# Four transformer blocks on one core: each engine skips a wait whose count it has already waited for, and probabilities share a semaphore with ACT's other results

## The chip, the cores and the metric

The kernel runs on one core of a Trainium2 chip. The metric is device time in microseconds of one execution. Three runs of the kernel before took 1000.65, 1001.06 and 1001.94 us; the median is 1001.06 us.

## The reference, cut to what matters

The input `x` and the context are 64 sequences of 64 tokens with 128 features. Four blocks follow one another, with eight attentions in all (numbered 0 to 7 in the kernel):

```python
# L0: causal attention, attention to the context, MLP (16 heads of 8; keys beyond a counted length are masked)
x1 = layernorm(x + mha(x, x, causal=True));  x2 = layernorm(x1 + mha(x1, context))
x  = layernorm(x2 + mlp(x2))
# L1: pre-norm attention to the normed context, silu MLP of width 512
# L2: pre-norm causal attention, attention to the context, relu MLP of width 512
# L3: three layers of 4 heads of 32, key and query masks, each:
enc = layernorm(q + softmax(mask(Q @ K.T / sqrt(32))) @ V * query_mask)
enc = leaky_relu(enc @ Wff + bff) + enc
```

Nothing of this mathematics changes.

## The kernel before, in words

The 64 sequences are taken as two groups (0 and 1) of four streams (0 to 3) of eight sequences. Every step of every attention is a small piece of work on one engine: TensorE (PE) projects, transposes, forms scores and multiplies probabilities with values; ScalarE (ACT) moves results out of PSUM and takes exponentials; VectorE (DVE) takes row maxima, norms and masks; GpSimd (POOL) finishes the norms. What each engine does, in which order, is written out by hand in the table `ORDER`: an entry such as `0.1.2 pk@4` means group 0, attention 1, stream 2, step `pk` (key projection), into PSUM bank 4. `walk` (L632) issues the steps of one engine in that order. No planner runs; the order is the same before and after the change.

Engines tell each other of finished work through semaphores that only count up. `Signal.mark` (L406) adds one to a semaphore when an instruction ends and notes the count that stands for that event; `Signal.at` (L411) gives semaphore and count to wait for. ACT counts most of its results on `operand` and the exponentials (the probabilities, L1053) on `probs`; DVE counts on `vec`, POOL on `pool`, PE's finished banks on `filled0` to `filled7`, and the values of an even quarter on `spent`. Since an engine works in order, a count reached on ACT's semaphore says that all earlier ones of it were reached too.

Before a PE step come two kinds of waits. One is for its operand, for example `pe.wait_ge(*operand.at("x", ...))`. The other is for room in PSUM: `Banks.take` (L435) looks up who read the bank's last content and waits for each of these readers' counts (L440). The program is built twice, the first time to learn all counts, so that a wait may name an event that is issued later in the text.

Lines that matter: L440 (wait for room), L707 (transposes), L720 (projections from feature-major operands), L826 (values' projection), L850 and L860 (small matmuls of one pass that spread masks and maxima), L953 and L958 (scores with mask terms), L967 to L977 (probabilities times values), L991 (transposing values back), L1018 (ACT's moves out of PSUM), L1050 (ACT's wait for a free slot of probabilities), L1371 to L1408 (DVE's masks and maxima).

Of the kernel before, what the change touches and what calls it, by code (L numbers as in the profile page):

```python
# [419 lines left out]

class Banks:
# [59 lines left out]
def network(nc, x, ctx_in, weights, columns, rows, const32, const16, out, known):  # L481
# [5 lines left out]
    with ExitStack() as ctx:  # L487
# [48 lines left out]
        O = Y  # L536
# [60 lines left out]
        probs = sig("probs")  # L597
# [42 lines left out]
        with nc.Block() as block:  # L640
# [41 lines left out]
            def _(pe):  # L682
                held, places = {}, []

                def fill(n, width, rows_, columns_, *uses):

                    loaded(pool, "warm")
                    held.update(zip(uses, banks.take(pe, places, width, *uses), strict=True))
# [10 lines left out]
                def room(*use):  # L699

                    return held.pop(use) if use in held else banks.take(pe, places, 1, use)[0]
# [22 lines left out]
                def loaded(signal, *event):  # L724

                    if signal.name not in loads:
                        loads.add(signal.name)
                        pe.wait_ge(*signal.at(*event, ago=section.group))

                def step(name, a, s):  # L730
# [21 lines left out]
                    if name == "ctx":  # L752
                        pe.wait_ge(*c_in[s].at())
                        turn(C[s], use)
                    elif name == "x":
                        if a == 0:
                            pe.wait_ge(*c32_in.at(ago=section.group))
                            pe.wait_ge(*x_in[s].at())
                        elif a in (3, 5):
                            pe.wait_ge(*vec.at("wo" if a == 3 else "down", a, s))  # L760
                        else:
                            pe.wait_ge(*pool.at("enc", a, s))
                        turn(X[s] if a else Xin[s], use)
                    elif name == "x1":
                        pe.wait_ge(*(vec if a == 8 and section.group == GROUPS - 1 else pool).at("x1", a, s))
                        turn(X[s], use)
                    elif name == "q":
                        pe.wait_ge(*vec.at("q", a, s))
                        turn(Y[s], use)
                    elif name == "kv":  # L770
                        pe.wait_ge(*vec.at("kv", a, s))
                        turn(Y2[s], use)
                    elif name == "fc1":
                        pe.wait_ge(*operand.at("x1", a, s))
                        feature_major(xf[s], "fc1", use)
                    elif name == "fc2":
                        pe.wait_ge(*operand.at("fc1", a, s))
                        token_major(hid[s][:, 2, :], "fc2", use)
                    elif name == "o":
                        pe.wait_ge(*vec.at("O", a - 1, s, 1))  # L780
                        turn(O[s], use)
                    elif name == "wo":
                        pe.wait_ge(*operand.at("o", a, s))
                        token_major(of[s], f"wo{a - 1}", use)
                    elif name[:2] == "up":
                        pe.wait_ge(*operand.at("x" if a == 3 else "q", a, s))
                        feature_major(xf[s], f"u{a - 1}_{name[2]}", use)
                    elif name == "down":
                        pe.wait_ge(*(vec if a == 3 else operand).at("up3", a, s))
# [6 lines left out]
                    elif name == "ff":  # L796
                        pe.wait_ge(*operand.at("x1", a, s))
# [8 lines left out]
                    elif name == "pk":  # L806
                        pe.wait_ge(*operand.at(*kv_event(a, s)))
                        feature_major(kv_of(a, s), f"wk{a}", use)
                    elif name == "pq":
                        pe.wait_ge(*operand.at(q_step(a), a, s))  # L810
                        feature_major(xf[s], f"wq{a}", use)
                    elif name == "pv":

                        src, pairs = kv_of(a, s), PAIRS[a]
                        pe.wait_ge(*operand.at(*kv_event(a, s)))
# [14 lines left out]
                    elif name == "first":  # L830

                        pe.wait_ge(*vec.at("qf", a, s))
                        pe.wait_ge(*operand.at("Kpar", a, s))
# [7 lines left out]
                    elif name == "length":  # L841
                        pe.wait_ge(*vec.at("nz", a, s))
# [3 lines left out]
                    elif name == "ksum":  # L846

                        pe.wait_ge(*vec.at("kz", a, s))
# [3 lines left out]
                    elif name in ("maskrow", "maxrow"):  # L852
                        pe.wait_ge(*vec.at("lm" if name == "maskrow" else "nm", a, s))
# [8 lines left out]
                    elif name == "A0":  # L862
                        if KEYMASK[a]:
                            pe.wait_ge(*vec.at("lrow", a, s))
                        banked = score_banks("A", a, s, 0)
                        pe.wait_ge(*operand.later(("Kpar", a, s), ("qpair1" if PAIRS[a] == 8 else "qpair0", a, s)))
# [6 lines left out]
                    elif name == "B0":  # L873
                        if KEYMASK[a]:
                            pe.wait_ge(*vec.later(("mrow", a, s), ("kms", a, s)))
                        else:
                            pe.wait_ge(*vec.at("mrow", a, s))
# [61 lines left out]
                def score_banks(kind, a, s, half):  # L939
# [3 lines left out]
                    return early + banks.take(pe, places[len(early):], 2, *uses[len(early):])  # L943
# [40 lines left out]
                def turn_values(a, s, half):  # L984

                    pe.wait_ge(*operand.at(f"t{half}", a, s))
# [7 lines left out]
                def values_wide(a, s, half):  # L994
                    if half == 0:
                        pe.wait_ge(*probs.at(a, s, 0))
                        pe.wait_ge(*operand.at("V", a, s))
# [17 lines left out]
            def _(act):  # L1015
                def move(dst, src, use, *event, f=ACT.Copy, **kw):

                    act.wait_ge(*banks.ready(*use))  # L1018
# [4 lines left out]
                def loaded(signal, *event):  # L1023

                    if signal.name not in loads:
                        loads.add(signal.name)
                        act.wait_ge(*signal.at(*event, ago=section.group))
# [3 lines left out]
                def step(name, a, s):  # L1031
# [9 lines left out]
                    if name == "pv" and a == 0 and section.group == 0:  # L1041
                        act.wait_ge(*pool.at("zero", s))
# [3 lines left out]
                    if name[0] == "e":  # L1046
                        v = int(name[1])
                        act.wait_ge(*banks.ready("B", a, s, v))
                        if place in held:
                            act.wait_ge(*emptied(*held[place]))  # L1050
# [4 lines left out]
                                       ).then_inc(*banks.drain(("B", a, s, v), probs, a, s, v))  # L1055
# [4 lines left out]
                    elif name == "ctx":  # L1060
                        act.wait_ge(*vec.at("kv", 2, s))
                        act.wait_ge(*vec.at("kz", 5, s))
# [13 lines left out]
                    elif name[:2] == "up" and a == 3:  # L1076
                        c = int(name[2])
                        if c >= 2:
                            act.wait_ge(*vec.at(f"up{c - 2}", a, s))
# [40 lines left out]
                act.wait_ge(*pool.at("warm"))  # L1120
# [4 lines left out]
            def _(dve):  # L1125
                def moments(src, *tag, made=None):

                    for j in range(NT):
                        if made:
                            dve.wait_ge(*vec.at(*made, j))  # L1130
                        dve.bn_stats(stats[lane(tag)][:, j, :], src[:, j, :]).then_inc(*vec.mark("stats", *tag, j))  # L1131
                    for j in range(NT):
                        dve.wait_ge(*vec.at("stats", *tag, j))
                        dve.bn_aggr(mv[lane(tag)][:, j, :], stats[lane(tag)][:, j, :]).then_inc(*vec.mark("mv", *tag))  # L1134

                def norm(dst, src, *tag):

                    s = tag[-1]
                    dve.wait_ge(*pool.at("rstd", *tag))
# [8 lines left out]
                def norm_affine(name, *tag):  # L1148
# [3 lines left out]
                    dve.wait_ge(*vec.at("mv", *tag))  # L1152
# [4 lines left out]
                    if final(a):  # L1157
                        dve.wait_ge(*vec.at("scaled", *tag))
                        dve.wait_ge(*pool.at("rstd", *tag))
# [12 lines left out]
                def present(a, s, op, absolute):  # L1172
# [3 lines left out]
                    dve.wait_ge(*vec.at("am", a, s))  # L1176
                    dve.tensor_scalar(qm[s][:], am[s][:], 0.0, None, ALU.not_equal).then_inc(*vec.mark("qm", a, s))

                def outputs(a, s, half):
# [16 lines left out]
                    if a == 0 and half == 0 and section.group:  # L1196
                        dve.wait_ge(*pool.at("enc", 8, s, ago=1))
                    dve.wait_ge(*banks.ready(*use))
                    dve.reciprocal(by_head(rd), t[:, :, :, dh]).then_inc(*vec.mark("rd", a, s, half))  # L1199
                    dve.wait_ge(*vec.at("rd", a, s, half))  # L1200
# [10 lines left out]
                    if QUERYMASK[a]:  # L1211
# [3 lines left out]
                        dve.wait_ge(*vec.at("rq", a, s, half))  # L1215
# [5 lines left out]
                def split_biases():  # L1221

                    dve.wait_ge(*c32_in.at())
                    dve.wait_ge(*cols_in.at())
                    i = COLUMNS.index("u2_b0")
                    dve.tensor_scalar(half[:], cols[:, i:i + 4], 0.5, None, ALU.mult).then_inc(*vec.mark("half"))
                    dve.wait_ge(*split_in.at())
                    dve.wait_ge(*pool.at("blank split"))
# [3 lines left out]
                    for k in range(n):  # L1232
                        sum_ = split[0:3, 2 * k:2 * k + 2, :].rearrange("p n c -> p (n c)")
                        dve.tensor_copy(part[k][0], whole[k]).then_inc(*vec.mark("part", k, 0))
                        dve.wait_ge(*vec.at("part", k, 0))
                        dve.tensor_tensor(rest[k], whole[k], part[k][0], ALU.subtract).then_inc(*vec.mark("rest", k))
                        dve.wait_ge(*vec.at("rest", k))
                        dve.tensor_copy(part[k][1], rest[k]).then_inc(*vec.mark("part", k, 1))
                        dve.wait_ge(*vec.at("part", k, 1))
# [3 lines left out]
                        dve.wait_ge(*vec.at("high", k))  # L1243
                        dve.scalar_tensor_tensor(out=sum_, in0=part[k][1], scalar=K32("ident")[0:3, 1:2], in1=sum_,
                                                 op0=ALU.mult, op1=ALU.add).then_inc(*vec.mark("middle", k))
                        dve.wait_ge(*vec.at("middle", k))
# [5 lines left out]
                def loaded(signal, *event):  # L1252

                    if (signal.name, *event) not in loads:
                        loads.add((signal.name, *event))
                        dve.wait_ge(*signal.at(*event, ago=section.group))

                def step(name, a, s):
# [7 lines left out]
                    if name == "qm":  # L1266
                        if a == 0:
                            dve.wait_ge(*x_in[s].at())
                            present(a, s, ALU.max, True)
                            dve.wait_ge(*vec.at("qm", a, s))  # L1270
                            dve.tensor_copy(m0[s][:], qm[s][:]).then_inc(*vec.mark("m0", s))
                        elif a == 1:
                            dve.wait_ge(*pool.at("x1", a, s))
# [270 lines left out]
```

## Time and profile before

| | |
|---|---|
| median of three runs | 1001.06 us |
| the profiled execution | 1002.01 us, of which the span from first to last instruction is 1000.0 us |
| PE busy | 904.4 us, 18602 passes (a float32 matmul that is no transpose takes two) |
| weight loads (PEld) busy | 657.6 us |
| DVE busy | 780.6 us, 2202 instructions |
| ACT busy | 606.3 us, 889 instructions |
| POOL busy | 321.4 us, 389 instructions |
| mean granted TensorE clock | 0.985 of full speed |

### The profile page before, as it was taken

To read this page: it belongs to the slowest core of one execution; us is meant where nothing else is said; L and a number is where in the kernel's file an instruction comes from. 1 tells how busy PE (TensorE), PEld (TensorE's weight loads), DVE (VectorE), ACT (ScalarE), POOL (GpSimd) and SP (SyncE) were. 2 spreads that over 40 slices of the span, in tenths; PEclk is the share of its full clock that TensorE was granted. 3 is DMA by queue.
4 is the path that set the end of the run, shared out by engine and by line. 5 is a ranking of instruction groups with operands and counts; after the bars stand their busy time and mean duration, and the time that the engine had idled before them with its cause. 6 is when DMAs were issued, how large, how long until landed. Compare 5 with 4: busy or idle time off the path is not lost.

```text
span 1000.0 us, 42125 instructions
## 1 busy us (share of the span) xinstructions
PE 904.4 (90%) x18602; PEld 657.6 (66%) x18602; DVE 780.6 (78%) x2202; ACT 606.3 (61%) x890; POOL 321.4 (32%) x389
## 2 busy tenths in 40 slices
PE   8788898799998999989899889979999989998886
PEld 4466666477676776666666666756767676766654
DVE  4799999985668575888779998987776675578787
ACT  5356776567867655445565575747777766444542
POOL 4023344520111123455642322634111111246543
PEclk9899999999999999999999998989999999999999
DMA  8000000000000000000000000000000000000001
GB/s 274 2 24 21 7 3 3 1 2 4 2 3 3 3 13 12 24 3 3 13 24 14 3 3 3 4 2 2 4 2 3 3 4 2 3 2 3 2 3 44
DMA packets 13733, 13.69 MB, mean 14 GB/s; under 512 B 617, under 2 KB 13170, under 8 KB 13298
## 3 DMA queue, kind: packets, MB, share of 16 engines
q1 hardware_dynamic: 13554, 11.00, 3.5%
q8 instruction: 149, 2.44, 1.0%
q14 instruction: 30, 0.25, 0.1%
HBM read 8.91 MB, written 2.10 MB: 11 GB/s over the span
## 4 chain that ended last, share of the span: by engine, by line
PE 28%; DVE 19%; POOL 4%; ACT 3%; issue 2%; POOLq 0%; ACTq 0%
PE pair L720 6%; DVE mx L1408 4%; PE pair L958 3%; PE pair L793 3%; PE pair L977 3%; PE pair L707 2%; PE pair L953 2%; DVE stats L1131 2%; PE pair L826 2%; DVE Y L1205 2%; DVE X L1286 2%; PE pair L991 1%; DVE Y L1154 1%; PE pair L714 1%; ACT PT L1053 1%
## 5 line engine op out<-in xcount | busy, mean ns | idle before, releaser
L1053 ACT ACTIVATE PT<-pair 128x1024 f32<-128x1024 f32 x184 | 184.5, 1025 | 120.4 <-PE pair L958 85.9
L1408 DVE TENSOR_REDUCE mx<-pair 128x16 f32<-128x1024 f32 x184 | 218.8, 1216 | 45.4 <-PE pair L958 37.7
L720 PE MATMUL pair<-xf,W_all 128*128 128x512 f32 x336 | 175.0, 621 | 4.4 <-ACT xf L1019 2.5
L1435 POOL TENSOR_SCALAR ve<-mv 128x4 f32<-128x4 f32 x64 | 17.0, 265 | 434.0 <-DVE mv L1134 433.9
L958 PEld LDWEIGHTS pair<-KQ 32*128 32x128 f32 (+1 forms) x3840 | 108.4, 158 | 24.3 <-issue 3.9
L958 PE MATMUL pair<-KQ 32*128 32x128 f32 (+1 forms) x3840 | 119.9, 255 | 4.0 <-DVE Y L1154 1.2
L1019 ACT ACTIVATE KQ<-pair,c 128x512 f32<-128x512 f32 x160 | 101.3, 689 | 32.0 <-PE pair L720 31.5
L1019 ACT ACTIVATE KQ<-pair,cols 128x512 f32<-128x512 f32 x120 | 81.2, 691 | 43.0 <-PE pair L720 42.8
L1019 ACT ACTIVATE V<-pair 64x512 f32<-64x512 f32 x128 | 79.4, 621 | 39.7 <-PE pair L826 37.9
L977 PE MATMUL pair<-PT,V 128*32 128x64 f32 x5120 | 93.8, 222 | 6.6 <-ACT PT L1053 3.0
L977 PEld LDWEIGHTS pair<-PT,V 128*32 128x32 f32 x5120 | 78.1, 111 | 29.9 <-issue 13.4
L1019 ACT ACTIVATE xf<-pair 128x512 f32<-128x512 f32 x80 | 47.4, 596 | 52.5 <-PE pair L707 52.1
L720 PEld LDWEIGHTS pair<-xf,W_all 128*128 128x128 f32 x336 | 53.6, 191 | 34.3 <-issue 14.2
L1131 DVE BATCH_NORM_STATS2 stats<-X 128x6 f32<-128x128 f32 x320 | 69.7, 280 | 2.2
L1019 ACT ACTIVATE T<-pair 128x512 f32<-128x512 f32 x80 | 47.9, 599 | 38.3 <-PE pair L977 37.8
L1437 POOL TENSOR_TENSOR rstd<-ve,expo 128x4 f32<-128x4 f32 x64 | 67.1, 1049 | 5.3
L1332 DVE SCALAR_TENSOR_TENSOR X<-pair,X 128x512 f32<-128x512 f32 x40 | 27.5, 687 | 48.0 <-PE pair L714 27.1
L1199 DVE RECIPROCAL rd<-pair 128x32 f32<-128x32 f32 (+1 forms) x128 | 37.6, 294 | 33.5 <-PE pair L991 19.8
L793 PEld LDWEIGHTS pair<-W_all,KQ 128*128 128x128 f32 x512 | 59.9, 195 | 4.7 <-issue 1.5
L793 PE MATMUL pair<-W_all,KQ 128*128 128x128 f32 x512 | 62.0, 280 | 0.3 <-ACT V L1019 0.2
L1459 POOL TENSOR_TENSOR X<-X,row 128x512 f32<-128x512 f32 x44 | 57.6, 1309 | 3.4
L707 PE MATMUL pair<-c,X 128*128 128x128 f32 x288 | 46.0, 283 | 13.0 <-POOL X L1459 7.3
(126 smaller groups left out, 1689.8 us busy)
## 6 DMA issues: line engine op xcount, KB each, us to landing
W_all<-weights SPq DMA_DIRECT2D x1, 2880.0 KB, 13.9
Xin<-x SPq DMA_DIRECT2D x8, 256.0 KB, 2.9
C<-ctx SPq DMA_DIRECT2D x8, 256.0 KB, 4.0
out<-X SPq DMA_DIRECT2D x8, 256.0 KB, 2.5
row<-rows SPq DMA_DIRECT2D x1, 1024.0 KB, 7.3
c<-const SPq DMA_DIRECT2D x1, 390.0 KB, 5.7
W_all<-weights SPq DMA_DIRECT2D x1, 192.0 KB, 3.0
c<-const SPq DMA_DIRECT2D x1, 93.0 KB, 2.0
```

The lines of the kernel that those rows point to most:

```text
L707: mm = pe.transpose(t[:, 128 * j:128 * j + 128], src[:, j, :], K32("ident"))
L720: pe.matmul(t[:, 0:TOK], W(name), src[:], start=True, stop=True).then_inc(*banks.full(*use))
L793: mm = pe.matmul(t[:, 128 * j:128 * j + 128], hid[s][:, c, 128 * j:128 * j + 128], W(f"d{a - 1}_{c}"), start=c == 0, stop=c == 3)
L958: last[u] = pe.matmul(banked[u // 2][:, at:at + 2 * S], stationary[rows_, seq].rearrange("p r t -> p (r t)"), moving[rows_, seq].rearrange ...
L977: mm = pe.matmul(outputs[s, v // 2][32 * c:32 * c + WIDE, at:at + S], V8_padded[s][:, first:first + WIDE], p[:, c // 2, b, c % 2, :], star ...
L1019: act.activation(dst, src, f, **kw).then_inc(*banks.drain(use, operand, *event))
L1053: act.activation(PT[:, place, :], banks.of("B", a, s, v)[:], ACT.Exp, scale=float((D // (2 * PAIRS[a])) ** -0.5)).then_inc(*banks.drain((" ...
L1131: dve.bn_stats(stats[lane(tag)][:, j, :], src[:, j, :]).then_inc(*vec.mark("stats", *tag, j))
L1199: dve.reciprocal(by_head(rd), t[:, :, :, dh]).then_inc(*vec.mark("rd", a, s, half))
L1408: dve.tensor_reduce(dst, banks.of("A", a, s, v)[:].rearrange("p (u m t) -> p u m t", u=2, t=S), AX.X, ALU.max).then_inc(*banks.drain(("A", ...
L1437: g_.tensor_tensor(rstd[i][:], ve[i][:], expo[:, 0, :], ALU.pow).then_inc(*pool.mark("rstd", *tag))
L1459: g_.tensor_tensor(X[s][:], X[s][:], rowb(name + "_b").unsqueeze(1).broadcast_to((P, NT, 128)), ALU.add).then_inc(*pool.mark(*tag))
```

## The change

A class `Once` stands between an engine's program and its waits. It keeps, for each semaphore, the highest count this engine has waited for, and sends a wait only for a higher one. PE, ACT, DVE and POOL each get one, and every wait of theirs goes through it (SP's stay as they are). The semaphore `probs` is dropped: the exponentials count on `operand`.

```diff
+class Once:
+    def __init__(self, engine):
+        self.engine, self.passed = engine, {}
+
+    def wait_ge(self, sem, count):
+        if self.passed.get(sem.num, 0) < count:
+            self.passed[sem.num] = count
+            self.engine.wait_ge(sem, count)
...
-    def take(self, pe, places, width, *uses):
+    def take(self, once, places, width, *uses):
...
         for sem, count in due.items():
-            pe.wait_ge(self.sems[sem], count)
+            once.wait_ge(self.sems[sem], count)
...
-        probs = sig("probs")
...
             def _(pe):
+                once = Once(pe)
...
                     elif name == "pk":
-                        pe.wait_ge(*operand.at(*kv_event(a, s)))
+                        once.wait_ge(*operand.at(*kv_event(a, s)))
...
                 def values(a, s, v):
-                    pe.wait_ge(*probs.at(a, s, v))
+                    once.wait_ge(*operand.at("probs", a, s, v))
                     if v == 0:
-                        pe.wait_ge(*operand.at("V", a, s))
+                        once.wait_ge(*operand.at("V", a, s))
...
             def _(act):
+                once = Once(act)
                 def move(dst, src, use, *event, f=ACT.Copy, **kw):
-                    act.wait_ge(*banks.ready(*use))
+                    once.wait_ge(*banks.ready(*use))
...
-                                       ).then_inc(*banks.drain(("B", a, s, v), probs, a, s, v))
+                                       ).then_inc(*banks.drain(("B", a, s, v), operand, "probs", a, s, v))
```

All other waits of PE, ACT, DVE and POOL change in the same way, from `engine.wait_ge` to `once.wait_ge`. No instruction that computes or moves data, no buffer and no order changes.

## Rows read from the trace of the kernel before

**Rows 1.** The page: busy time by engine, and the chain by engine.
```profile
PE 904.4 (90%) x18602; PEld 657.6 (66%) x18602; DVE 780.6 (78%) x2202; ACT 606.3 (61%) x890; POOL 321.4 (32%) x389
...
PE 28%; DVE 19%; POOL 4%; ACT 3%; issue 2%; POOLq 0%; ACTq 0%
```
**Rows 2.** The waits of PE: who, for whom, us in total, times, longest.
```profile
PE pair L953 <- DVE mx L1408: 9.3, 13, 2.8
```
**Rows 3.** Helpers by line: count, ns least/median/most, first and last start in us.
```profile
L440 PEldq EVENT_SEMAPHORE  x965: 51/51/3388, 7.1 to 991.7; - x193
...
L866 PEldq EVENT_SEMAPHORE  x64: 51/51/1464, 18.3 to 971.3; - x64
...
L1050 ACTq EVENT_SEMAPHORE  x181: 17/17/17, 48.5 to 976.6; - x181
...
L1018 ACTq EVENT_SEMAPHORE  x31: 17/17/38, 5.4 to 750.9; - x31
...
L1331 DVEq EVENT_SEMAPHORE  x24: 21/21/21, 186.9 to 880.2; - x24
```
**Rows 4.** The chain of waits, long handovers to PE: start us, us, what.
```profile
480.31 0.14 issue
480.44 0.32 PE pair L860 x2
...
647.76 0.14 issue
647.90 0.56 PE pair L860 x4
...
929.29 0.14 issue
929.43 1.10 PE pair L720 x2
```
**Rows 5.** The chain of waits, short handovers to PE and one to ACT.
```profile
442.84 0.05 issue
442.89 0.18 PE pair L850
...
682.90 0.02 issue
682.92 1.27 ACT KQ L1019 x2
...
993.62 0.05 issue
993.67 0.39 PE pair L799
```
**Rows 6.** PE and its loads in time: start us, us, line, what, idle before.
```profile
152.48 0.34 PEld L826 LDWEIGHTS pair<-W_all,kf 128*64 128x64 f32 x8 [0.18 <-issue]
...
907.60 0.50 PE L803 MATMUL pair<-W_all,xf 128*128 128x128 f32 x3
907.93 0.17 PE L850 MATMUL pair<-kz,c 128*128 128x8 bf16 x1
907.96 0.19 PE L860 MATMUL pair<-c,nm 128*128 128x64 bf16 x1
908.07 0.67 PE L720 MATMUL pair<-xf,W_all 128*128 128x512 f32 x1
```
**Rows 7.** The chain of waits, places where PE itself is the chain.
```profile
652.29 1.72 PE pair L720 x4
...
692.37 0.03 PE pair L860
```
**Rows 8.** Stretches: us, busy by engine (count), granted clock, DMA share, GB/s.
```profile
658.81:662.22 3.41, 1.75 (x34) 1.14 (x31) 3.38 (x5) 0.60 (x1) 0.00 (x0) 1.00 0.00 0
...
607.60:614.43 6.83, 6.83 (x102) 5.23 (x92) 5.37 (x11) 1.86 (x3) 0.00 (x0) 0.50 0.01 2
...
662.22:665.63 3.41, 3.41 (x34) 1.80 (x29) 3.37 (x14) 1.02 (x1) 0.00 (x0) 0.50 0.02 5
```

More of the change, by code:

```diff
@@ L687, in fill @@
                     loaded(pool, "warm")
-                    held.update(zip(uses, banks.take(pe, places, width, *uses), strict=True))
+                    held.update(zip(uses, banks.take(once, places, width, *uses), strict=True))
                     for _ in range(n):
@@ L699, in room @@
                 def room(*use):
-                    return held.pop(use) if use in held else banks.take(pe, places, 1, use)[0]
+                    return held.pop(use) if use in held else banks.take(once, places, 1, use)[0]
                 def turn(src, use):
@@ L727, in loaded @@
                         loads.add(signal.name)
-                        pe.wait_ge(*signal.at(*event, ago=section.group))
+                        once.wait_ge(*signal.at(*event, ago=section.group))
                 def step(name, a, s):
@@ L756, in step @@
                         if a == 0:
-                            pe.wait_ge(*c32_in.at(ago=section.group))
-                            pe.wait_ge(*x_in[s].at())
+                            once.wait_ge(*c32_in.at(ago=section.group))
+                            once.wait_ge(*x_in[s].at())
                         elif a in (3, 5):
-                            pe.wait_ge(*vec.at("wo" if a == 3 else "down", a, s))
+                            once.wait_ge(*vec.at("wo" if a == 3 else "down", a, s))
@@ L761, in step @@
                         else:
-                            pe.wait_ge(*pool.at("enc", a, s))
+                            once.wait_ge(*pool.at("enc", a, s))
                         turn(X[s] if a else Xin[s], use)
                     elif name == "x1":
-                        pe.wait_ge(*(vec if a == 8 and section.group == GROUPS - 1 else pool).at("x1", a, s))
+                        once.wait_ge(*(vec if a == 8 and section.group == GROUPS - 1 else pool).at("x1", a, s))
                         turn(X[s], use)
@@ L830, in step @@
                     elif name == "first":
-                        pe.wait_ge(*vec.at("qf", a, s))
-                        pe.wait_ge(*operand.at("Kpar", a, s))
+                        once.wait_ge(*vec.at("qf", a, s))
+                        once.wait_ge(*operand.at("Kpar", a, s))
                         t = room(*use)
@@ L852, in step @@
                     elif name in ("maskrow", "maxrow"):
-                        pe.wait_ge(*vec.at("lm" if name == "maskrow" else "nm", a, s))
+                        once.wait_ge(*vec.at("lm" if name == "maskrow" else "nm", a, s))
                         t = room(*use)
@@ L984, in turn_values @@
                 def turn_values(a, s, half):
-                    pe.wait_ge(*operand.at(f"t{half}", a, s))
+                    once.wait_ge(*operand.at(f"t{half}", a, s))
                     t = room("O", a, s, half)
@@ L995, in values_wide @@
                     if half == 0:
-                        pe.wait_ge(*probs.at(a, s, 0))
-                        pe.wait_ge(*operand.at("V", a, s))
+                        once.wait_ge(*operand.at("probs", a, s, 0))
+                        once.wait_ge(*operand.at("V", a, s))
                     V = V2[s].rearrange("p b h r d -> p (b h r d)")
@@ L1026, in loaded @@
                         loads.add(signal.name)
-                        act.wait_ge(*signal.at(*event, ago=section.group))
+                        once.wait_ge(*signal.at(*event, ago=section.group))
                 held = {}
@@ L1214, in outputs @@
                                           ).then_inc(*vec.mark("rq", a, s, half))
-                        dve.wait_ge(*vec.at("rq", a, s, half))
+                        once.wait_ge(*vec.at("rq", a, s, half))
                         f = rq
@@ L1255, in loaded @@
                         loads.add((signal.name, *event))
-                        dve.wait_ge(*signal.at(*event, ago=section.group))
+                        once.wait_ge(*signal.at(*event, ago=section.group))
                 def step(name, a, s):
@@ L1414, in _ @@
             def _(g_):
+                once = Once(g_)
                 section.group = 0
```

173 lines of the change are left out of this document (87 added, 86 removed).

## The prediction

> **What bounds the kernel now.** I read the page first. PE is busy 904.4 us of 1000.0, so it idles 95.6 us; DVE comes next with 780.6 [rows 1]. The page's chain can be followed back only to 438 us, so its shares add up to 56% and stand for the second half: PE has half of what is covered, DVE a third, POOL and ACT the rest, and 2% is "issue", time between a release and the start that it allows [rows 1]. So no single engine is the limit. The path runs through PE for a while, leaves it for a row maximum or a norm, and comes back. The waits of PE say the same: the largest entry, scores that wait for a row maximum, is 9.3 us in 13 times [rows 2]. A gain must come either from where PE takes over from another engine, or from where PE works without pause but not at its own pace.
>
> Next I asked the trace for the lines that hold waits. PE's queue has 965 helpers at L440 and 64 at L866, with a least and median time of 51 ns; seven more at four other lines make 1036. ACT has 181 and 31 of 17 ns, DVE's largest group is 24 of 21 ns [rows 3]. Times up to 3388 ns are helpers that really waited; those stay.
>
> **What the change removes.** No view shows counts, so I walked each engine's written order with the counts its events get. On PE 1181 instructions have waits: 176 have one, 829 two, 145 three, 27 four, 4 five. With the last riding and the others in helpers of up to two, this makes 829 + 145 + 2 x 27 + 2 x 4 = 1036, the number in the trace. Then I struck every wait whose count the engine had already waited for, with the exponentials counted among `operand`. There remain 278 instructions with no wait, 675 with one, 220 with two and 8 with three, so 228 helpers: 808 go. The commonest case is a step whose operand wait and room wait name the same semaphore, 386 of the 829; in 162 it is the very same count. With `probs` kept apart 240 would remain, so that part of the change is worth 12 helpers.
>
> On ACT 212 helpers become 112, on DVE 55 become 29, on POOL 45 become 43. The 278 waits that rode on PE's loads where now none is left vanish too.
>
> **What one removed helper is worth.** If each stood on the path at its 51 ns, 808 would be worth 41 us; if all were hidden, nothing. The truth depends on where it stands, in three cases.
>
> *A. PE waits for another engine.* The chain shows how long a handover to PE takes. Between 438 us and the end there are 21 of 0.13 to 0.14 us, the first at 480.31, the last at 929.29 [rows 4], and 17 of 0.04 to 0.05, from 442.84 to 993.62 [rows 5]. Setting these beside the order explains the two sizes: in the long ones the count that came last sat in a helper, in the short ones on the load itself, with a helper, if any, done before. At 647.76, for instance, helper and load named the same count of `vec`. The difference is 0.09 us. Of the 21, the change leaves 14 without a helper; 7 keep one and I give those nothing. Following the chain by the same rule over the whole span, with the counts in hand, I find 39 such places, 3.4 us. Off the path there are some 50 more.
>
> *B. PE is not waiting, but its sequencer hands out too slowly.* After small matmuls PE runs out of handed-out work. L860 starts 0.03 us after L850 at 907.93, when it was already handed out; L720 behind it, with a helper, comes 0.11 after [rows 6]. The same small matmul takes 0.03 on the chain at 692.37 [rows 7], and 0.14 each where four with helpers follow one another at 647.90 [rows 4]. On the chain I count 20 places with 0.03 to 0.10 us above the pace of the same pair of shapes elsewhere, 1.3 us in all, the first at the load of 152.48, the last at 908.07 [rows 6]. Places inside the stretches of low clock are left out, since there the pace itself differs.
>
> *C. PE has work handed out.* At 652.29 four passes of L720, two matmuls with waits between them, take 1.72 us, 0.43 each [rows 7], the pace of the two passes inside one matmul. The helper passed while PE worked. This is most of the 808, at zero. Were that cover gone, each would cost what B does, 0.03 to 0.10 us.
>
> The Trainium skill ("TensorE: Matmul & The Clock Gate", section on the array of 32x32 parts) gives TensorE a queue of 64 entries. By it a satisfied helper would always be hidden, B would be zero, and A alone would give 998. The row at 652.29 agrees, the one at 908.07 does not: a queue that is nearly empty covers nothing.
>
> **The other engines.** A helper of ACT takes 17 ns, so its 100 are worth at most 1.7 us; DVE's 26 at 21 ns 0.5 us [rows 3]. I take nothing. The handover to ACT in the chain is already 0.02 us [rows 5], and the struck waits are those that were long satisfied, mostly a second move from the same bank, while the engine works on the first. POOL's two are nothing, SP is unchanged. A riding wait that is satisfied I also take as free: the matmul at 652.29 has one and keeps its pace. Its bounds are zero and 278 times the 0.03 us between L850 and L860 [rows 6], 8 us, if every one cost a whole step of the queue; the row at 652.29 is the nearest and stands at zero.
>
> **Counting probabilities on `operand`.** A wait now names a count that covers ACT's earlier results too. In the trace each of ACT's 889 instructions ends after the one before it, so nothing is waited for that would not be over. The cost is zero; were it not so, one of ACT's moves, 0.64 us (1.27 for two [rows 5]), would have to be waited out at some of the 184 exponentials.
>
> **The sum.** A and B are 4.7 us of the path as it is. That is close to a ceiling: when this path shortens, another that was almost as long may decide. I take 4 us. The profiled execution took 1002.0 us, 2 of them around the span; it becomes 998.0. The median of the runs shown lies 0.9 lower, so I predict **997.0 us**.
>
> **Rivals.**
> *All hidden.* The saved handovers only move PE ahead to the next row maximum or norm, which comes when it comes, or the queue covers them as above. For it: DVE has a third of the chain and 78% of the span [rows 1], and its own handovers don't change. Against it: a late release of PE delays what DVE gets next, so a shorter handover shortens a loop through both. Its time is 999.5 to 1001.5, say 1000.5.
> *More than the path's count.* If the riding waits or the 0.03 us of hand-out count at many boundaries in C, say 0.01 us at 600 of them, 6 us more: 991. Against it is the 0.43 us pace.
> *The clock turns it round.* The granted clock falls to its lower level (1.2 GHz, half) in stretches of 3.41 and 6.83 us. Before the one at 662.22 PE was busy 1.75 us of 3.41, then 3.41 of 3.41 at half clock [rows 8]; a short one costs up to 1.7 us, a long one as at 607.60 3.4. There are six in the span before its last 4 us, 27.3 us together. The change makes PE finish sooner and then wait longer in one piece for the same maximum, so a light stretch may newly fall under what keeps the clock up. To end above 1003.1 it must eat the 4 us and add 2: from 997.0 three more short stretches, 5.1 us, give 1002.1, and four give 1003.8, as two long ones do; four is the point from which it decides. Against it: less idling before releases also means fuller stretches.
> *It does not do what it says.* If the remaining waits left the helpers in place, nothing changes; but a wait that isn't called can't be built. I fold it into the first rival.
>
> **How the numbers follow.** About 0.2%, 2 us, can be told from no change, so faster means under 999.1 and slower above 1003.1. The forecast, 995.5 to 999, has 0.55; more than the count 0.16; all hidden 0.22; the clock 0.07, of which 0.05 ends slower. The part of the forecast and of the larger gain below 999.1 is 0.71; same gets 0.24. Eight tenths lie between 992 and 1001: the lower end takes most of the larger gain, the upper end most of what is hidden.
>
> **What would show it.** In the changed trace PE's helpers number some 230 instead of 1036, almost all still at L440 (its line moves down with the new class), and ACT's about 112. The handovers to PE of 0.14 us become 0.05 for about two in three of them, and the chain's "issue" falls. Small matmuls in a row, L850 and L860, follow one another at 0.03 to 0.06 us. DVE's and ACT's mean times per instruction stay. The forecast is wrong if helpers fall as counted and handovers stay at 0.14 (then it is not the helper that makes them long), if PE's back-to-back pace of 0.43 us gets shorter (then helpers were never hidden), or if the low-clock stretches change by more than two.

## The result, and the profile after

The changed kernel takes 991.26 us (median of four; 987.57 to 991.89), the kernel before 1000.86 us beside it: ratio 0.9896, interval 0.987 to 0.9921. The forecast was 997.0 us with a range down to 992.0. The direction was right, the gain 9.6 us where 4 were expected.

First the page after: busy time by engine and the chain by engine, as in [rows 1].

```profile
PE 899.9 (91%) x18602; PEld 653.3 (66%) x18602; DVE 780.7 (79%) x2202; ACT 605.7 (61%) x890; POOL 321.0 (32%) x389
...
PE 49%; DVE 37%; ACT 6%; POOL 5%; issue 3%; DMA 0%; SPq 0%; POOLq 0%; ACTq 0%; DVEq 0%
```

PE's busy time fell by 4.5 us and its idle time by 6.2; DVE, ACT and POOL are as they were. So the gain sits on PE, the larger part of it between PE's instructions. The helpers by line, to be set beside [rows 3]; one line sends them all now, L430 in the new class:

```profile
L430 PEldq EVENT_SEMAPHORE  x221: 51/51/2206, 4.1 to 961.7; - x111
L430 ACTq EVENT_SEMAPHORE  x112: 17/17/17, 5.4 to 860.5; - x112
...
L430 DVEq EVENT_SEMAPHORE  x29: 21/21/21, 6.5 to 979.6; - x29
```

PE has 221 (228 were forecast), ACT 112, DVE 29 and POOL 43, as forecast. The chain of waits after (start, duration, what), at two handovers to PE:

```profile
639.64 0.05 issue
639.69 0.40 PE pair L872 x3
...
918.65 0.14 issue
918.79 1.10 PE pair L732 x2
```

The first is the place of 647.76 in [rows 4]: 0.05 instead of 0.14, and one L872 fewer on the path. The second answers to 929.29 there and is still 0.14, since it keeps two waits. Over the whole chain 53 of 84 handovers to PE last 0.04 to 0.05 us and 17 last 0.13 to 0.14. The chain of the kernel before can't be followed that far, but that of a kernel with its PE unchanged can (`others_only`, below): 27 and 40 of 101. Of those 40, 24 are short after, compared pass for pass. All gaps before PE on the chain sum to 12.2 us there and to 6.2 after, but 4.1 and 0.7 us of these are stalls of over 0.4 us where PE waits for nobody; handovers and pacing alone fall from 8.2 to 5.5 us. PE's order in time behind small matmuls, as in [rows 6]:

```profile
897.37 0.17 PE L862 MATMUL pair<-kz,c 128*128 128x8 bf16 x1
897.40 0.19 PE L872 MATMUL pair<-c,nm 128*128 128x64 bf16 x1
897.43 1.10 PE L732 MATMUL pair<-xf,W_all 128*128 128x512 f32 x2
```

L732 now starts 0.03 us after L872, where 0.11 passed before. The shorter handovers of the forecast's sum are thus seen. Its pacing is not shown by this place: in `others_only`, where PE sends all its helpers, the same matmul also starts 0.03 us after the one before it. There the helpers had run 0.5 to 0.9 us ahead of it; in the kernel before the last of them ran 0.1 us ahead. What is seen doesn't make 9.6 us.

PE does the same 18602 passes in the same order in every kernel here but for the helpers, so two traces can be laid over each other pass by pass. I split the lead of one over the other into four: the start (to 40 us); passes in or next to a stretch that either trace has at the lower clock (1.2 GHz, 0.50 in the rows); jumps over 0.4 us that stay, mostly inside one group of matmuls; and the rest, the **smooth part**, which is where handovers and pacing must show. In us:

```
pair of profiles                    all   start  clock  jumps  smooth
before       -> after              10.7    2.5    3.0    1.8    3.4
before_again -> after              11.4    0.3    8.3   -0.3    3.2
others_only  -> after              10.5    0.2    5.3    1.2    3.8
before       -> all_sent           13.3    2.9    3.2    1.5    5.8
single_helper-> single_ride         8.1    2.0   -3.7    3.8    6.0
last_last    -> last_first          6.8    2.4    1.8    0.0    2.7
after        -> last_first          5.2    1.7    1.3    0.9    1.3
last_first_b -> last_first          8.9    3.6    5.8    0.0   -0.5
```

The last pair is one and the same kernel, profiled twice. Start and clock there are chance of the run, and they are as large as the smooth part of the change or larger; the smooth part of one kernel differs by 0.5 us. The smooth part is steady: 3.3 to 4.1 us in all eight pairs of `before` or `others_only` with `after`, `after_again`, `pe_only` or `probs_apart`.

### The profile page after: what moved, and what is told of

It reads as the page before. It is cut to its first block, busy times and chain, and to the rows that moved or that the text cites. A ratio compares the mean times of both kernels' runs of the same rounds, so it can differ in the third digit from the quotient of the medians.

```text
span 989.3 us, 41182 instructions
## 1 busy us (share of the span) xinstructions
PE 899.9 (91%) x18602; PEld 653.3 (66%) x18602; DVE 780.7 (79%) x2202; ACT 605.7 (61%) x890; POOL 321.0 (32%) x389
## 4 chain that ended last, share of the span: by engine, by line
PE 49%; DVE 37%; ACT 6%; POOL 5%; issue 3%; DMA 0%; SPq 0%; POOLq 0%; ACTq 0%; DVEq 0%
PE pair L732 10%; DVE mx L1422 9%; PE pair L970 6%; PE pair L805 6%; PE pair L989 5%; PE pair L719 4%; PE pair L965 4%; DVE stats L1145 4%; PE pair L838 3%; DVE Y L1168 3%; PE pair L1003 2%; DVE X L1300 2%; PE pair L726 2%; DVE Y L1219 2%; ACT PT L1066 2%
## 5 line engine op out<-in xcount | busy, mean ns | idle before, releaser
L732 PE MATMUL pair<-xf,W_all 128*128 128x512 f32 x336 | 174.0, 618 | 3.3 <-ACT xf L1032 2.1
L732 PEld LDWEIGHTS pair<-xf,W_all 128*128 128x128 f32 x336 | 53.5, 190 | 33.1 <-issue 11.4
```

Of the source, the lines that this page charges most:

```text
L732: pe.matmul(t[:, 0:TOK], W(name), src[:], start=True, stop=True).then_inc(*banks.full(*use))
```

## The experiments

**Which engine, and which part of the change.**

> The changed kernel unchanged, for a second profile and more times. Three parts of its gain of 9.6 us are told apart by it: the smooth part, some 4 us gained along the whole program, which the forecast's handovers and pacing account for; the start, 2.4 us, where DVE waited 0.42 us instead of 2.85 us for the last small load; and the clock, whose 3.4 us stretches at 0.50 (each costs about 1.7 us) moved. Theory 1 (the smooth part belongs to the change, start and clock are chance of one profile): median 989 to 993 us, the small load lands anywhere from 22.3 to 25 us in the new profile, the low stretches lie elsewhere, and the times differ by about 1.7 us for each stretch. Theory 2 (the helpers are dearer than forecast and the whole gain is theirs): 991.3 us and a lead over the kernel before that grows evenly. Theory 3 (the start gain is caused by the change): the load lands at about 22.3 us again and the first 40 us again are 2.5 us shorter.

Measured: 991.46 us (989.69 to 992.28). The start was 0.7 us longer than in the first profile, two low stretches lay elsewhere, the smooth part agreed within 0.2 us.

```diff
-                once = Once(act)     # likewise Once(dve), Once(g_); probs = sig("probs") again
+                once = act
```

> Only TensorE leaves out the waits that it has waited for; ACT, DVE and GpSimd send all of theirs (212, 55 and 45 helpers, as before), and probabilities keep a semaphore of their own. TensorE has 232 helpers instead of 1036. Theory 1 (TensorE's handovers and pacing are the gain): all of it or nearly so, 991 to 993 us. Rival (a good part comes from the other engines, through ACT's 100 helpers of 17 ns and DVE's 26 of 21 ns on the way from one engine to the next, up to 2.2 us): 993 to 996 us. Rival (the shared semaphore of the probabilities is what pays): 997 us or more.

Measured: 990.66 us, ratio 0.992 [0.9895, 0.9946].

```diff
-                once = Once(pe)      # probs = sig("probs") again
+                once = pe
```

> ACT, DVE and GpSimd leave out their waits, TensorE sends all of its own (1036 helpers), probabilities keep a semaphore of their own. Theory 1: as before, 1000 to 1001.5 us. Rival (other engines' helpers count): 997 to 999.5 us, the complement of the kernel in which only TensorE changes. Rival (a shorter program as such loads earlier or moves the clock): between 995 and 999 us, with the small load at 22.3 us.

Measured: 998.33 us (994.38 to 1001.94), ratio 0.9996 [0.9972, 1.002].

```diff
-                    once.wait_ge(*operand.at("probs", a, s, v))
+                    once.wait_ge(*probs.at(a, s, v))
```

> All engines leave out their waits, but the probabilities keep a semaphore of their own: TensorE has 232 helpers instead of 221. Theory 1: as the changed kernel within 1 us, 990.5 to 992.5 us, since 11 helpers at 0.05 to 0.09 us on a path that holds few of them are worth 0.2 us at most. Rival (the shared semaphore counts, because a wait for probabilities is what TensorE stands at in each group of values): 993 to 996 us.

Measured: 990.9 us, ratio 0.9922 [0.9897, 0.9947]. So PE's waits are the whole gain as far as it can be told; of the other engines' waits and the shared semaphore nothing is seen (the interval of `others_only` leaves room for up to 2.8 us). The 17 runs of the kernel before beside these four were the surprise: 991.88 to 1001.82 us. The four beside the changed kernel had lain at its slow end.

**The kernel before, once more.**

> The kernel before unchanged, for a second profile. Theory 1 (the last small load's landing differs from run to run): DVE's wait for it is anywhere from 0.2 to 3 us, not 2.85 us again. Theory 3 (the change lets the load land earlier): 2.5 to 3 us again. The low stretch near 607 us, which was in both profiles with all of TensorE's helpers and in none of the four without: there again, if the helpers around it bring it about; absent in about every second profile, if it is chance.

Measured: 1002.69 us in its one timed run. In the first profile DVE waited for the last small load; in this one it has no such wait. The waits of DVE from 15 to 30 us (who, for whom; us in total, times, longest), first profile, then all of the second's:

```profile
DVE kf L1234 <- DMA kf<-rows: 2.9, 1, 2.9
```

```profile
DVE mx L1408 <- PE pair L958: 1.5, 1, 1.5
DVE nz L1359 <- PE pair L838: 1.2, 1, 1.2
DVE lrow L1394 <- PE pair L860: 1.0, 1, 1.0
DVE Qf L1353 <- ACT KQ L1019: 0.2, 1, 0.2
```

So the 2.5 us at the start were the first profile's bad luck and not the change. The low stretch near 607 us was there again.

**Where a helper costs.** Two waits on a count passed long ago, around each remaining wait:

```diff
+                self.engine.wait_ge(sem, old)
+                self.engine.wait_ge(sem, old)
                 self.engine.wait_ge(sem, count)     # pad_back: the two behind it
```

> The changed kernel with two dropped-like waits, on a count passed long ago, put ahead of each of TensorE's remaining waits: 1344 helpers instead of 221, and the wait that matters still rides on the matmul where it was alone. Theory 1 (a handover is dear only when the count that comes last sits in a helper; other helpers are hidden save where small matmuls follow each other): 1 to 2.5 us slower than the changed kernel, and handovers to TensorE stay at 0.045 us. Rival (each helper costs the same 0.012 us wherever it stands, since 808 fewer gave 9.6 us): 13 us slower.

> The same two waits put behind each remaining wait: again 1344 helpers, but the wait that matters now sits in a helper. Theory 1: each of the 59 short handovers on the chain becomes 0.135 us instead of 0.045 us, 5.3 us, beside the 1 to 2.5 us of the kernel with the waits ahead: 6 to 8 us slower than the changed kernel, some 998 us, more if the clock falls in more stretches. Rival (each helper costs the same): no difference from the kernel with the waits ahead.

Measured: 1003.82 and 1004.25 us, ratios 1.0053 [1.0031, 1.0074] and 1.0062 [1.0039, 1.0085]. They don't tell the theories apart. I had the order wrong, here and in the words on the kernel before: of several waits the one sent first rides on the matmul (in the trace, on its weight load), and the later ones become helpers; so the roles were exchanged. And where an instruction had two real waits, the kernel with the extra ones behind can have a real wait among three helpers, with handovers of 0.35 us. The gaps before PE on the two chains sum to 18.0 and 16.6 us against 6.2. Without stalls of over 0.4 us in which PE waits for nobody, that is 8.2 and 8.1 us more, of the 12.6 and 13.0 us that the kernels lost; the stalls are 3.6 and 2.3 us more. The next pair touches only the instructions with one wait left, with the same number of helpers in both:

```diff
+            counts = (count, old, old) if len(self.due) == 1 and old else (count,)   # single_ride
+            counts = (old, old, count) if len(self.due) == 1 and old else (count,)   # single_helper
```

> The changed kernel, with two waits on counts passed long ago added only where TensorE has one wait left, and placed so that the wait that matters still rides on the matmul: 897 helpers instead of 221. (The two padded kernels before this one also lengthened the places with several waits, where handovers became 0.195 to 0.353 us, and so did not tell the theories apart.) Theory 1 (a helper costs only where it ends a handover or small matmuls run behind one another): the smooth part of the program as in the changed kernel within 1.5 us, 991 to 993 us. Rival (each helper costs 0.009 to 0.012 us wherever it stands, as 12 us for 1123 gave): 6 to 8 us slower, 997 to 999 us. A third thing, stalls of about 1 us inside a group of matmuls where no instruction waits (0.75 us in all in the kernels with 221 to 232 helpers, 2.5 us with some 1000, 4.5 us with 1344), would add 1 to 2 us by the longer program.

Measured: 991.65 us, ratio 0.9933 [0.9909, 0.9956]; 897 helpers, as fast as with 221. Their smooth price is 0.7 to 1.0 us, not far above the 0.5 us by which one kernel differs from itself.

> The same 897 helpers, with the wait that matters put into the helper. Theory 1: of some 190 handovers of 0.046 us that become 0.135 us, about 59 lie on the chain: 5.3 us more than the kernel in which it rides. Rival (each helper costs the same): the same time as that kernel within 1 us.

Measured: 1000.43 us, ratio 1.0023 [0.9998, 1.0049]; 8.8 us more, 6.0 of them smooth. One handover of the chain, first in the kernel where the wait rides, then where it sits in the helper (matmuls carry a line of the new class here):

```profile
977.76 0.04 issue
977.80 0.61 PE pair L455
```

```profile
987.21 0.14 issue
987.34 0.48 PE pair L455 x2
```

Of 51 long handovers on the second chain 33 are short in the first, 3.0 us at 0.09 each; without stalls the gaps of the chains differ by these 3.0 us, so half of the smooth 6.0 us does not show as a longer handover on the chain. The rival that every helper costs the same is out.

**The place alone.** Waits of one instruction are gathered and sent in an order taken from the trace after; two on one semaphore are merged:

```diff
+        for name in sorted(most, key=lambda name: self.n not in LATE.get(name, ())):
+            self.engine.wait_ge(*most[name])     # last_last: without the "not"
```

> The changed kernel; of several waits of one instruction the one whose count came last in its trace is put so that it rides on the matmul, and two waits on one semaphore are merged: 189 helpers, and none of the 58 handovers of 0.135 us is left. Theory 1: 25 of these are on the chain, 0.09 us each, 2.2 us faster than the changed kernel, some 989 us. Rival (only the number of helpers counts): 0.3 us faster at most.

Measured: 990.5 us (986.22 to 994.12), ratio 0.9919 [0.9891, 0.9947]; one handover of 0.13 to 0.14 us is left on the chain, and all sum to 3.6 us, where the changed kernel has 5.5 without its stall. The time did not follow: theory 1 said 989, and over this run and its repeat below the sixteen times have a mean of 990.5 us, beside 990.9 for the kernels with the change.

> The same 189 helpers, with the wait whose count comes last put into the helper wherever there are two: 86 handovers of 0.135 us instead of 58. Theory 1: 1 us slower than the changed kernel, 3 us slower than the kernel in which the last wait rides. Rival: the same as that kernel.

Measured: 992.18 us, ratio 0.9929 [0.9907, 0.9952]. The smooth part differs by 2.7 us between the two, as theory 1 has it; the medians say 1.7 and are too scattered to add to that. Then such an order, taken from the trace before, on the kernel before with no wait fewer. Where two waits name one semaphore, the higher count rides, and the other asks for a count passed long ago:

```diff
+        for sem, count in sorted(most.values(), key=lambda at: self.n not in LATE.get(at[0].name, ())) + more:
+            self.engine.wait_ge(sem, count)      # more: (sem, old or 1) for a second wait on one semaphore
```

> The kernel before: TensorE sends as many waits as before (1216, in 1036 helpers), but of the waits of one instruction the one whose count came last in the trace of before is put so that it rides on the matmul, and of two waits on one semaphore the higher rides and the other waits for a count passed long ago. Of 163 handovers of 0.135 us one is left. Theory 1 (only the place of the last count matters): the smooth part falls by 3.5 to 4.5 us with not a helper fewer, 991 to 994 us; what is missing to the changed kernel would be clock and stalls. Rival (the number of helpers matters): 998.5 to 1000 us, as before.

Measured: **989.5 us** (986.82 to 993.02), ratio 0.9915 [0.9886, 0.9945], with every helper still sent. Its helpers, and its chain at the place of 929.29 in [rows 4]:

```profile
L491 PEldq EVENT_SEMAPHORE  x1036: 51/51/1439, 2.8 to 978.3; - x173
```

```profile
915.99 0.04 issue
916.03 0.70 PE pair L497
```

As much as the change gains is had without dropping a single helper. What pays is that the count which comes last rides on the matmul; dropping waits is one way to bring that about, and leaves 17 places undone.

**The low stretch near 607 us.**

```diff
+                    once.all_sent = (section.group, a) != (1, 1)   # local_once; local_full: ==, on the changed kernel
```

> The kernel before, with TensorE leaving out waits in the steps of attention 1 of the second group alone (48 of 1036 helpers fewer, all between 555 and 645 us). Theory 1 (the low stretch at 607 us hangs on the helpers just before it, which shift what TensorE does there): that stretch is gone, 2.6 us by itself, and the smooth part of 80 us of the program gives 0.3 us: 3 us below the kernel before in the profile. Rival (it hangs on where the program stands in time, the lead of 5 us got earlier): the stretch is still there and the time is that of before less 0.3 us.

Measured: 998.22 us, ratio 1.0004 [0.9986, 1.0023]. The stretch was gone from the profile, but the twelve runs say that nothing was gained.

> The changed kernel, with TensorE sending all its waits again in the steps of attention 1 of the second group (48 helpers, all between 555 and 645 us). Theory 1 (the low stretch near 607 us hangs on the helpers just before it): the stretch is there again, the median is 2.5 to 3 us above the changed kernel, 993.5 to 994.5 us. Rival (it hangs on where in time the program stands): no such stretch, 991 to 992 us.

Measured: 991.74 us, ratio 0.9927 [0.9905, 0.9948]; the stretch was not there. The theory that nearby helpers decide it falls. It was in fact in `all_sent` at 599.6 us, and it came and went in one and the same kernel (next).

**The start, and the fastest version.** The three small loads are issued ahead of the large one:

```diff
-                sp.dma_start(W_all[:, 3:, :], w[:, 3:, :]).then_inc(*w_in.mark(by=16))
                 for k in range(len(SPLIT) // 2):
...
+                sp.dma_start(W_all[:, 3:, :], w[:, 3:, :]).then_inc(*w_in.mark(by=16))
```

> The kernel in which the last wait rides (189 helpers), with the three small loads for DVE's split issued ahead of the 2.9 MB of weights instead of behind them. In the profiles so far TensorE reached the same matmul near 46 us of before anywhere from 40.9 to 46.1 us, and DVE's wait for these loads ended at the slow ones late. Theory 1 (that landing is what makes the start differ): no wait of DVE for these loads, the start at 41 us or less, 1 to 2 us faster than the kernel in which the last wait rides, 988.5 to 989.5 us. Rival (the weights land later by it, or the start is set by something else): 990 to 991 us.

Measured: **986.91 us** (985.56 to 988.43), ratio 0.9888 [0.9862, 0.9915], the fastest here, but not by its stated reason: DVE's wait for the load is gone (0.4 us in `last_first`), and yet PE reached the pass in question at 42.9 us against 41.0, since a low stretch at 30 us is in this profile and not in that one. Half of the theory fails: the landing is not what makes most of the start differ.

> The changed kernel with the three small loads for DVE's split issued ahead of the 2.9 MB of weights. Theory (the landing costs only where DVE is late for it, 0.2 to 1.4 us of wait in most profiles, 2.9 us in the first one): 0 to 1 us faster than the changed kernel, 990.3 to 991.3 us. Rival (the early loads are worth the 3.6 us by which they were below the kernel in which the last wait rides): 987 to 988 us.

> The kernel in which the last wait rides once more, since its six times ran from 986.2 to 994.1 us, to be set beside the one with the early loads (986.9 us). Theory (smooth part 1.4 us below the changed kernel): 988.5 to 990 us. Rival (early loads alone made the 3.6 us): 990.5 us or more.

Measured: `after_early` 988.77 us (987.34 to 994.16), ratio 0.9921 [0.989, 0.9953]; `last_first_b` 991.21 us (986.3 to 994.96), ratio 0.9926 [0.9902, 0.9949]. Whether the early loads give 2 to 4 us or the runs fell well is not settled; the intervals overlap. The repeat tells more. That kernel's two profiles have spans of 984.1 and 992.9 us at mean clocks of 0.991 and 0.982. First in the one, then in the other, the stretch before the place near 600 us and the work behind it (columns as in [rows 8]):

```profile
595.63:599.04 3.41, 1.48 (x38) 0.57 (x40) 3.34 (x7) 1.27 (x2) 0.71 (x1) 1.00 0.00 0
599.04:603.31 4.27, 4.00 (x119) 3.02 (x109) 4.17 (x8) 1.48 (x3) 0.00 (x0) 1.00 0.02 4
```

```profile
599.09:602.50 3.41, 1.49 (x58) 0.87 (x61) 3.34 (x7) 1.26 (x2) 0.40 (x1) 1.00 0.00 0
602.50:609.33 6.83, 6.83 (x105) 5.23 (x96) 5.42 (x10) 1.86 (x3) 0.00 (x0) 0.50 0.01 2
```

Before both, PE was busy 1.5 us of 3.41. Then one run stays at 2.4 GHz and the other falls to 1.2 GHz for 6.83 us, which costs it 2.6 us by the aligned passes. Nothing in the program differs.

## Why the prediction missed

**The counts** held to 3%: 221 helpers for 228, their lines, the durations of [rows 3].

**A, handovers.** Right in kind, too large in size. The sum prices 39 places as turned, 3.4 us. `others_only` has 40 long ones on its whole chain, of which 24 turn, about 2.2 us; the share that turns, two in three, held. `single_helper`, `last_last` and `all_sent` each move the smooth part the way that the place of the last count says, and no number of helpers does. The price is not the bare 0.09 us, though: 33 places went with 6.0 us, 25 with 2.7, up to 40 with 5.8. A saved handover gives 0.1 to 0.2 us of the smooth part; where more than 0.09 comes from is not shown.

**B and C, pacing and hidden helpers.** Right in order of size, not shown in kind: the place that B's row shows runs at the fast pace in `others_only` too. 676 helpers more, all where the last count rides, cost 0.7 to 1.0 us in the smooth part (`single_ride`); B was 1.3 us. PE's pace of 0.43 us inside L720 is the same after. The Trainium skill ("TensorE: Matmul & The Clock Gate", section on the array of 32x32 parts) gives TensorE a queue of 64 entries; by it all of them would be hidden. At 0.7 to 1.0 us for 676 of them, nearly all are.

**The sum.** 4 us (4.7 before the discount) stands beside a smooth part of 3.3 to 4.1. That the two agree so well is partly luck, with fewer places than counted and more gained at each.

**The step that failed** is the last one, "The median of the runs shown lies 0.9 lower, so I predict **997.0 us**", with all that the sum leaves out. It took the time before as a fixed level, and it put at nothing whatever is not A or B; the clock stands among the rivals, and there it is priced only as a loss. In 89 runs beside the kernels above, the kernel before took 991.9 to 1002.1 us, median 999.3, mean 998.4, with a mean granted clock of 0.978 to 0.994; the means of the five groups of runs lie between 997.8 and 999.0. The one profile and the three runs shown were at its slow end, with a start 2.8 us longer than in the second profile. The 22 runs of the four kernels with the change on PE took 987.6 to 992.3 us, mean 990.9. So of the 6.1 us between 997.0 and that mean, 2.6 are the level, 1001.1 instead of 998.4. The other 3.5 are what the sum put at nothing: the means are 7.5 us apart, not 4 and not 9.6.

**What the 7.5 us hold.** Part of them is the clock. At a mean clock of 0.990 to 0.992 the kernel before has 994.3 us (10 runs), the four kernels 989.0 (3 runs); at 0.986 to 0.988 it is 998.3 (30) and 991.2 (17). A line fitted to all kernels' runs, one slope and a level for each, gives 0.30 us for each us at the lower clock and a difference of 5.7 us (0.6 either way) at equal clock. By the same fit `all_sent` is 6.7 us below the kernel before, and `single_helper` 9.1 above `single_ride`, so whole times too follow the place of the last count. Smooth work makes 3.6 of the 5.7. The kernels with the change spend 24 us at the lower clock on average, `before` and `others_only` 30, which is 1.8 us more. That does not go with long handovers: `single_helper`, with 51 on its chain, spends 24 us there, `last_first`, with one to three, 28. Some 1.4 us may be jumps inside a group of matmuls where no instruction waits. One is in the first profile of before at 84.47 us, and the second profile has none at that place:

```profile
84.47 0.32 PE L977 MATMUL pair<-PT,V 128*32 128x64 f32 x8 [0.74 <-issue]
```

```profile
82.58 0.73 PE L977 MATMUL pair<-PT,V 128*32 128x64 f32 x38
```

They sum to 1.5 to 2.7 us in the three profiles with PE unchanged and to 0 to 1.2 in the four with the change, but to 0.9 in `single_ride` and 3.9 in `single_helper`, which have equally long programs. So the length of the program, my guess while I ran them, is not the cause. The pair differs only in the place of the last count, which hints that the jumps go with it; but it is one profile each, and by the table the two profiles of the kernel before differ by 2.1 us in their jumps. What makes the jumps, and why the clock was on average lower before, stays open.

**The rivals.** "All hidden" is out. "More than the path's count" named 991 us and was right by the number alone: of its mechanism, hand-out at boundaries of case C is worth 1 us at most by `single_ride`, and riding waits nothing that is seen, since `all_sent` has every one of them and is as fast. "The clock turns it round" had the right price for a short stretch (1.1 to 1.7 us in aligned passes, up to 1.7 forecast), too high a one for a long stretch (2.6 where 3.4 was said), and the wrong sign: I had priced the clock only as a loss, and I had named it as a rival of the change where it is a scatter of both kernels.

## What to carry to other kernels

Where an instruction has several waits, look at which of them comes last and let that one ride on the instruction: here that alone gave as much as the change, with every helper still sent. Before sizing a few us against a single profile, find out how far the same kernel's runs spread and whether they follow the granted clock; compare kernels at equal clock, or pass by pass outside the low stretches. An experiment on cost per instruction needs a pair with the same count and a different place.

## What the runs showed of the hardware

- The wait sent first is the one on the matmul (its weight load), later ones go to helpers ahead of it: sent (count, old, old) the handover is 0.044 to 0.047 us, sent (old, old, count) 0.135. In the padded kernels it is longer at some places, 0.196 (21 places of `pad_front`) or 0.352 (17 of `pad_back`); what makes these two differ was not looked into.
- Whether a satisfied helper costs something depends on when it runs: one and the same matmul behind two small ones starts 0.11 us after the second with the last helper 0.1 us ahead of it (`before`), and 0.03 us after it with the last helper 0.5 us ahead (`others_only`).
- The same program takes 984.1 or 992.9 us in the span; by the table its start and its clock make all of the difference. PE at 1.5 us busy in 3.41 is followed by half clock in one run and not in the other.
- Near 30 us the clock fell in all but three of the profiles (`single_ride`, `last_first`, `after_early`); those three reach the pass that the first profile of before does at 46.1 us by 40.6 to 41.0, the others at 42.5 to 44.7.
